# Turning the masked weights between the two projections, and selecting their triangles ahead of the scatter

**Trace summary.** The page is one execution under the profiler, slowest core; times in us unless marked ns, Lnnn a source line. Parts: engine busy times, 40 slices in busy tenths (PEclk is TensorE's granted clock), DMA queues, the critical chain, the costliest instruction groups (busy, mean ns, idle before and its releaser), DMA issues. The chain is left out here.

```text
span 2111.2 us, 50215 instructions
## 1 busy us (share of the span) xinstructions
PE 2042.4 (97%) x12045; PEld 1899.6 (90%) x12046; DVE 1741.4 (82%) x5454; ACT 1519.1 (72%) x3901; POOL 1407.4 (67%) x3348
## 2 busy tenths in 40 slices
PE   6999999999999999999999999999999999949997
PEld 4999999999999999999999999999999999938996
DVE  5788888888888888888888888888888888758997
ACT  4777777777777777777777777777777777728785
POOL 2556666666666666666666666766667666646887
PEclk9999999999999999999999999999999999969998
DMA  7011111311111111111111111111111111018995
GB/s 198 24 36 48 42 48 46 107 56 47 43 51 51 44 50 51 51 42 49 48 43 47 49 50 43 51 51 43 52 51 50 40 52 47 27 61 253 276 295 189
DMA packets 94338, 153.20 MB, mean 73 GB/s; under 512 B 17621, under 2 KB 70875, under 8 KB 94082
## 3 DMA queue, kind: packets, MB, share of 16 engines
q1 hardware_dynamic: 75972, 99.61, 16.4%
q0 software_dynamic: 17408, 50.62, 6.2%
q10 hardware_dynamic: 704, 0.10, 0.0%
HBM read 96.11 MB, written 57.32 MB: 73 GB/s over the span
## 5 line engine op out<-in xcount | busy, mean ns | idle before, releaser
L419 PE MATMUL bank<-wT_hi,own_hi 128*128 128x384 f32 x1536 | 514.1, 335 | 1.6 <-ACT bank L628 1.6
L421 PE MATMUL bank<-wT_hi,own_lo 128*128 128x384 f32 x1536 | 514.5, 335 | 0.0
L420 PE MATMUL bank<-wT_lo,own_hi 128*128 128x384 f32 x1536 | 513.7, 334 | 0.0
L433 PE MATMUL bank<-own_hi 128*128 128x512 f32 x768 | 323.4, 421 | 5.5 <-ACT bank L642 5.4
L649 ACT ACTIVATE bank<-bank,sum_own 128x384 f32<-128x384 f32 x256 | 141.4, 552 | 232.0 <-issue 195.3
L435 PE MATMUL bank<-own_hi,own_lo 128*128 128x512 f32 x768 | 301.0, 392 | 0.0
L434 PE MATMUL bank<-own_lo,own_hi 128*128 128x512 f32 x768 | 300.0, 391 | 0.0
L419 PEld LDWEIGHTS bank<-wT_hi,own_hi 128*128 128x128 f32 x1536 | 289.0, 188 | 2.0 <-ACT bank L628 1.9
L420 PEld LDWEIGHTS bank<-wT_lo,own_hi 128*128 128x128 f32 x1536 | 288.8, 188 | 0.0
L421 PEld LDWEIGHTS bank<-wT_hi,own_lo 128*128 128x128 f32 x1536 | 288.8, 188 | 0.0
L1181 POOL TENSOR_TENSOR own_lo<-hT,own_hi 128x384 fp32r<-128x384 f32 x256 | 260.5, 1018 | 18.7 <-ACT own_hi L695 18.2
(11 more groups left out here) (210 smaller groups left out, 5786.3 us busy)
## 6 DMA issues: line engine op xcount, KB each, us to landing
tok<-buckets SPq DMA_DIRECT2D x72, 388.0 KB, 4.7
x_in<-in_x_dram SPq DMA_DIRECT2D x128, 192.0 KB, 2.6
x_res<-in_x_dram SPq DMA_DIRECT2D x128, 192.0 KB, 2.4
adj_in<-in_adj_dram SPq DMA_DIRECT2D x128, 64.0 KB, 2.6
buckets<-pads SPq DMA_DIRECT2D x9, 388.0 KB
out_dram<-out_rows,row_ids POOLq DMA_INDIRECT x144
buckets<-rows,dest_words POOLq DMA_INDIRECT x128, 2.8
w_top<-in_L_ffn_w_dram SPq DMA_DIRECT2D x2, 768.0 KB
```

The lines of the kernel that those rows point to most:

```text
L419: pe.matmul(o, hi, w_hi(l, m, c), start=False, stop=False, skip_group_check=True)
L420: pe.matmul(o, hi, w_lo(l, m, c), start=False, stop=False, skip_group_check=True)
L421: last = pe.matmul(o, lo, w_hi(l, m, c), start=False, stop=(c == C - 1), skip_group_check=True)
L433: pe.matmul(own_bank[:], hi, own_w_hi, start=False, stop=False, skip_group_check=True)
```

**Timings so far.**

| what | value |
|---|---|
| median of 3 runs | 2113.92 us (2113.15 to 2115.05) |
| profiled execution's own time | 2113.02 us |
| span of the profile | 2111.2 us |
| TensorE matmul busy | 2042.4 us, 97% of the span |
| TensorE weight load busy | 1899.6 us, 90% |
| VectorE busy | 1741.4 us, 82% |
| ScalarE busy | 1519.1 us, 72% |
| GpSimd busy | 1407.4 us, 67% |

**Reference program.**

```python
def layer(h, params):                       # h: (128 samples, 128 tokens, 384); two layers
    u = einsum('bid,bjd->bij', h, h) / sqrt(384)
    a = softmax(u, axis=-1)
    delta = a * adjacency_matrix
    attn = delta / (sum(delta, axis=-1, keepdims=True) + 1e-10)
    hl, hs, hr = h @ wl.T + b_l, h @ ws.T + b_s, h @ wr.T + b_r
    ctx = (attn * upper) @ hl + diagonal(attn)[..., None] * hs + (attn * lower) @ hr
    return relu(layernorm(ctx, eps=1e-12) * g + beta)

x = x + graph_layers(layernorm(x), adj)
# feed-forward stage on all 16384 tokens, n = layernorm(x):
#   route_prob = softmax((n @ enc_w + enc_b) @ sw_w + sw_b); expert = argmax; 8 experts, hidden width 64
#   x = x + (gelu(n @ w1[expert] + b1[expert]) @ w2[expert] + b2[expert]) * max(route_prob)
```

**Change tried.** On TensorE the transpose of `delta` moves from behind the router work to directly ahead of the right projection; in the first slot of a step the router matmuls (`logits`) also come ahead of the right projection, and so between left projection and transpose. ScalarE takes the high part of the turned weights (`high_deltaT`) ahead of the high part of the right projection. VectorE takes their low part (`low_deltaT`) ahead of the low part of the right projection. GpSimd cuts the triangles ahead of the scatter and no longer behind it. Since the turned weights share a bank with the router's turned logits and with two chunks of the turned output rows, the waits that protect that bank change with the order: `turn_x1_first` and `turn_logits` now wait for this unit's low part (`n + 1`), a wait for `logits_read` is added to TensorE and ScalarE once per batch of four samples, and VectorE's extra wait ahead of `read_logits` goes. No instruction that computes is added or removed.

```diff
--- before.py
+++ after.py
@@ -565,21 +565,24 @@
                             if u:
                                 n, odd = number(u, half)
                                 project_left(u, n, odd)
-                                project_right(u, n, odd)
                             turning = half == 1 and sample(i, key, TURN_LAG)
                             routed = half == 0 and sample(i, key, LOGIT_LAG)
                             counted = half == 1 and batch_end(i, key, PLACE_LAG)
                             scored = half == 1 and batch_end(i, key, LOGIT_LAG)
+                            read_back = half == 0 and batch_end(i, key, LOGIT_LAG + 1)
                             if routed:
                                 logits(*routed, n + 2 if t else UNITS)
+                            if u:
+                                if read_back:
+                                    pe.wait_ge(logits_read, read_back[0] + 1)
+                                turn_delta(n)
+                                project_right(u, n, odd)
                             if counted:
                                 places(*counted, n, u)
                             if turning:
-                                turn_x1_first(*turning, n)
+                                turn_x1_first(*turning, n + 1 if u else n)
                             if scored:
-                                turn_logits(*scored, n)
-                            if u:
-                                turn_delta(n)
+                                turn_logits(*scored, n + 1 if u else n)
                             if turning:
                                 turn_x1_last(*turning, n + 2 if t else UNITS)
                             if t:
@@ -747,6 +750,9 @@
                                 seed_left(u, n)
                                 seed_right(u, n)
                             if turned_over:
+                                read_back = batch_end(i, key, LOGIT_LAG + 1)
+                                if read_back:
+                                    act.wait_ge(logits_read, read_back[0] + 1)
                                 high_x1T(turned_over[0], n)
                             if u:
                                 exponentials(n, odd)
@@ -759,11 +765,11 @@
                                 split_w2(*w2_turn(i, half))
                             if u:
                                 high_left(n)
+                                high_deltaT(n)
                             if finished:
                                 relu(finished[0])
                             if u:
                                 high_right(n)
-                                high_deltaT(n)
                             if t:
                                 copy_hT(n + 2, odd, t[1], turned_over)
                             elif turned_over:
@@ -1119,13 +1125,10 @@
                                 scale_shift(w, *number(w, 1 - half))
                             if u:
                                 low_left(n)
+                                low_deltaT(n)
                                 low_right(n)
                             if scored:
-                                if u:
-                                    dve.wait_ge(deltaThi_ready, n + 1)
                                 read_logits(*scored)
-                            if u:
-                                low_deltaT(n)
                             if half == 0 and known(i + 2, 0, key + 2) and not (isinstance(i, int) and i < LAG):
                                 x_stats(i + 2, key % 2)
                                 x_moments(i + 2)
@@ -1294,11 +1297,11 @@
                             chosen = half == 0 and batch_end(i, key, PLACE_LAG)
                             if chosen:
                                 count(*chosen)
-                            for s, k, slot in leaving(i, key, half):
-                                scatter(s, slot)
                             if u:
                                 cut_high(n)
                                 cut_low(n)
+                            for s, k, slot in leaving(i, key, half):
+                                scatter(s, slot)
                             if half == 0 and known(i + 2, 0, key + 2) and not (isinstance(i, int) and i < LAG):
                                 x_scale(i + 2)
                             if measured:
```

**Estimate beforehand.** The prediction took TensorE to bound the graph stage. A gain of 0 to 3 us and a cost of 0 to 3 us summed to no change: 2114 us, range 2107 to 2122.

**Outcome.** The edit cost 6.5% of the run time.

The changed kernel takes 2252.34 us (median of 8 runs, 2249.02 to 2255.11), the kernel before 2115.41 us on the same occasions (8 runs, 2113.15 to 2117.09). The ratio is 1.0649, with a 95% interval of 1.0637 to 1.066. The difference is 136.9 us. The profiled execution of the changed kernel took 2249.56 us, with a span of 2247.8 us.

The account below looks back on a forecast made before the run.

Parts of the forecast that it names:

- TensorE bounds the stage: Graph stage, 200 to 1800 us: TensorE busy 1596.28 of 1600 us, so only its own instruction stream can move the end.
- The gain is at most 3 us: Earlier triangles for the aggregation: TensorE waited for them only 2.7 us in three places, so at most 3 us gained.
- A transpose costs 0.11 us wherever it stands: Moved transpose on TensorE: 0.11 us saved at the old place, 0.11 us paid between projections, zero over 256 units.
- The only new deadline: Masked scores due when the left projection ends: tight once per four samples, 0.1 us stall in 32 batches, 3 us.
- the stronger other side: Shifted ScalarE and VectorE copies make scores or router inputs late: 128 stalls of 0.15 us, plus 19 us; slower, chance 0.25.

**Why the prediction was wrong.**

The prediction was "no change", 2114 us with a range of 2107 to 2122, and the time came to 2252.34 us, 6.5% above before. The main cause is one wait on TensorE. The masked weights, the router's turned logits and the first two turned chunks of a finished row block share one PSUM bank. Before, the chunks were turned ahead of the masked weights and waited for VectorE's read of the previous unit, which lay 5.25 us back. In the change the masked weights come first, so the chunks wait until VectorE has read this unit's. TensorE then stands still in 128 of 256 slots (a slot is TensorE's work on one sample in one layer), and such a slot grew from 7.16 to 8.27 us. With the chunks turned ahead of the masked weights again, and all the rest of the change kept, the kernel took 2120.92 us. With that wait alone put into the kernel before, it took 2311.69 us in its one run.

Point by point:

- **TensorE bounds the stage, so only its own stream counts.** Right, and the run with the chunks put back shows it (busy 1597.61 of 1600 us). But the sum then has to go through every wait in that stream.
- **The gain is at most 3 us, since TensorE hardly waited for the triangles.** Right as a bound. GpSimd's wait for the high half of the turned weights fell from 87.5 to 16.2 us. With the chunks put back, the high half's triangles still came earlier (2.12 and 1.66 us ahead of the aggregation in the two kinds of slot, 1.14 and 0.81 before), and the kernel was no faster than before.
- **A transpose costs 0.11 us wherever it stands, so the move costs nothing.** Nearly right. With the new wait gone the kernel still takes 5.0 us more than before (ratio 1.0025, interval 1.0015 to 1.0034), and both kinds of slot are longer by 0.04 us (7.16 to 7.20 and 7.06 to 7.10 us, from 400 to 1600 us). The loads show where, in the slots without row transposes, in the changed kernel. The transposes of the next unit's rows now stand directly behind the right projection, and their first pitch is 0.175 us where it was 0.110; the first pitch of the right projection behind the moved transpose is 0.111 us where it was 0.173, so these two cancel. The next five loads of the right projection follow each other at 0.176 to 0.184 us where it was 0.173, and these 0.03 us are most of the 0.04. Why they are slower was not tested.
- **The only new deadline is that the masked scores stand when the left projection ends.** This step failed. The scores did come in time: ahead of the moved transpose the changed kernel shows two waits, 0.8 us in all. The other new deadline stood in the diff, `n + 1 if u else n` in the call that turns the chunks, and the prediction named it nowhere and gave it no price. Rows of before, shown below this list, would have priced it.
- **Slower was given as the stronger other side, at 2133 us, through late scores.** The side was right; mechanism and size were not.

The rows that price the missed wait stand in the timeline of the kernel before, around one start of the chunks' transposes (line 479; line 879 is the low part of the masked weights, line 421 here the right projection's last product):

```profile
1018.85 0.34 PE L421 MATMUL bank<-wT_hi,own_lo 128*128 128x384 f32 x1
...
1019.03 0.38 PE L479 MATMUL bank<-ident,rows 128*128 128x128 f32 x2
...
1020.08 0.55 DVE L872 TENSOR_TENSOR right_lo<-bank,right_hi 128x384 fp32r<-128x384 f32 x1
...
1020.54 0.28 DVE L879 TENSOR_TENSOR turned_lo<-bank,turned_hi 128x128 fp32r<-128x128 f32 x1
```

The low part ends at 1020.82. Moved ahead of the low part of the right projection (a pitch of 0.46 us on VectorE) it would end at 1020.36, still 1.3 us behind the 1019.03 at which line 479 started. In the changed kernel the median from the projection's last product to line 479 was 1.24 us, where it had been 0.18.

Why could the loss not be absorbed? The wait closes a loop. TensorE's 512-wide products for the next unit stand behind the chunks. VectorE's row maximum waits for those products, and from there VectorE goes through masking, diagonal, statistics, centring, scaling and the low part of the left projection before it reads the masked weights: 4.87 us from the start of the row maximum to that of the low part, by means in the slots with line 479 from 400 to 1600 us. Then TensorE may go on. While TensorE waits, VectorE makes no headway later, because it next waits for TensorE in turn: its wait ahead of the row maximum rose from 54.2 to 156.1 us, both from 200 to 1800 us. The slot follows this chain in every kernel that has the wait. It took 8.27 us with a chain of 4.87 us in the changed kernel, 7.92 with 4.52 where the low part stands one instruction earlier, and 8.73 with 5.35 where the wait was put alone into the kernel before: what the slot has beside the chain, mostly TensorE's own work behind the wait, is 3.4 us each time. Taking 0.46 us out of that loop, with the low part one instruction earlier (0.11 us of it came back elsewhere), gave back 43.2 us; putting GpSimd's scatter ahead of its triangles again, which is outside the loop, gave nothing (2250.87 us).

As for why such a wait is there at all: the Trainium skill, "PSUM — Partial Sum Buffer", section "PSUM bank collisions raise a hardware error", says that a write of TensorE and a read of VectorE in one bank and partition quadrant must be kept apart by semaphores even where the columns differ. The kernel's waits follow that rule, since the chunks and the masked weights lie in different columns. No run here left the wait out, so nothing here shows what would happen then.

**What to carry to other kernels.**

When a write to a shared PSUM bank moves ahead, look at every other writer of that bank: each one's guard moves from the previous reader to the new one, and the move costs the time from where the writer is due to the end of the new read. Here that was 1.3 us by the rows of the kernel before, and each slot with such a writer grew by 1.11 us; the old read had ended 5.25 us ahead of its writer. In a diff, a changed count in a wait of the bounding engine deserves a price of its own, worked out from the rows of the engine that releases it. If several transposes share a bank, keep them together and put the one that others must read soon last among them: that order cost 5 us here where the other cost 137.

**What the runs showed of the hardware that was not expected.**

The sum over the diagonal on VectorE, which reads `delta` and `ident` from SBUF, does not finish while GpSimd's split of the turned rows runs, if the split began first. Two places, the changed kernel with the low part of the masked weights one instruction earlier on VectorE first, then the changed kernel itself:

```profile
1006.64 1.02 POOL L1184 TENSOR_TENSOR own_lo<-hT,own_hi 128x384 fp32r<-128x384 f32 x1
...
1006.75 1.06 DVE L831 CUSTOM_DVE_ANT_0 diagonal<-delta,ident 128x128 f32<-128x128 f32 x1
```

```profile
1004.14 1.02 POOL L1184 TENSOR_TENSOR own_lo<-hT,own_hi 128x384 fp32r<-128x384 f32 x1
...
1005.19 0.29 DVE L831 CUSTOM_DVE_ANT_0 diagonal<-delta,ident 128x128 f32<-128x128 f32 x1
```

Begun 0.11 us behind GpSimd it takes 1.06 us and ends 0.15 us behind it; begun after GpSimd's end it takes 0.29 us. From 600 to 1400 us of the changed kernel the 50 sums that did not overlap the split took 0.29 to 0.30 us, and the 54 that did took 0.73 us in the mean and up to 1.17. 47 of these ended 0.14 to 0.16 us behind the split. The other 7 had begun ahead of it, by 0.01 to 0.11 us; they took 0.29 us, and there the split took up to 1.15 us where it takes 1.02 alone. With the low part one instruction earlier 61 of 107 overlapped, at a mean of 0.81 us: moving one instruction changed how two engines met, and took back about a quarter of the gain. The Trainium skill, "SBUF — State Buffer", section "Who interferes with whom", says that a VectorE instruction with two SBUF inputs contends with a GpSimd instruction that reads SBUF; the trace agrees, with 0.29 us against up to 1.17.
